# Recommendation tower: twelve embedding tables picked by matmul in pairs, instead of nine singly

### Which function is being tuned?

```python
e = jnp.stack([tbl_0[ids[:, 0]], ..., tbl_26[ids[:, 26]]], axis=1)   # 512 x 27 x 128, f32
z = einsum('bnd,bmd->bnm', e, e)[:, i, j]                             # i < j: 351 columns
h = jnp.concatenate([z, dense_ctx], axis=1)                           # 512 x 367
h = jnp.maximum(h @ W_top1 + b_top1, 0.0)                             # 367 x 512
h = jnp.maximum(h @ W_top2 + b_top2, 0.0)                             # 512 x 256
y = h @ W_top3                                                        # 256 x 1
```

### What does the change do?

Twelve tables are picked, in six pairs; 15 tables are gathered (60 indirect transfers). Five pairs have 1000 rows, the last pair (tables 0 and 5) 1250, ten on each partition, and is picked in two halves of 256 samples, so that the interaction of chunks 0 and 1 can begin after the first. The ids are loaded once as 12 x 512 and spread over partitions by a matmul (`spread`) and a ScalarE copy. One VectorE instruction makes the one-hots of both tables of a pair; ScalarE makes none. The four `acc` banks take two pairs in turn; `embT` is laid out by sample, then feature. `w1` and `w2` are loaded after the last pick. The interaction goes in quarters, `gram(chunk, region, half)`, placed by hand between the layers and the last pick; the last chunk's last four tables are transposed into two banks, and its layer 1 runs whole, after its move.

```diff
-PICKED = (3, 4, 7, 8, 12, 13, 16, 19, 20)
+HOTBUFS = 10
+PAIR = 2
+SETS = ((3, 4), (7, 8), (12, 13), (16, 19), (20, 26), (0,5))
+PICKED = tuple(t for tables in SETS for t in tables)
...
+            def spread(p):
+                if p >= 1:
+                    pe.wait_ge(s_wanted, p)
+                for t in range(WIDTH[p]):
+                    last = nc.tensor.matmul(wide[:, t, :], chooser[:, FIRST[p] + t, :], ids_f[:, :],
+                                            start=True, stop=True)
+                last.then_inc(s_spread, 1)
...
+            def pick(p):
...
+                for k in range(first, PER_ROW[p]):
+                    pe.wait_ge(s_onehot, HOT[p] + k + 1)
+                    for t in range(WIDTH[p]):
+                        times(high, t, k, False, False)
+                        last = times(low, t, k, False, k == PER_ROW[p] - 1)
+                    last.then_inc(s_used, 1)
...
+            def pick_last(half, k0, k1):
+                p = LASTSET
+                cols = slice(half * (B // 2), (half + 1) * (B // 2))
+                if k0 == 0:
+                    pe.wait_ge(s_pickout, p - 1 + half)
...
+                for k in range(k0, k1):
+                    if half == 0:
+                        pe.wait_ge(s_onehot, HOT[p] + k + 1)
+                    for t in range(WIDTH[p]):
+                        for part in (high, low):
+                            last = nc.tensor.matmul(acc[:, pick_bank(p, t, half), cols], part[:, p % 2, t, k, :],
+                                                    onehot[:, (HOT[p] + k) % HOTBUFS, t, cols],
...
+            for p in range(LASTSET):
+                if p >= 1:
+                    spread(p + 1)
+                pick(p)
+                for n in range(done, WHILE_PICKING[p]):
+                    transposes(n)
...
+            pick_last(0, 0, last_rows)
+            pick_last(1, 0, last_rows // 2)
+            gram(0, 0, 0)
+            pick_last(1, last_rows // 2, last_rows)
+            gram(0, 0, 1)
+            transposes(8)
+            gram(0, 1, 0)
+            gram(0, 1, 1)
+            transposes(9)
+            gram(1, 0, 0)
+            gram(1, 0, 1)
+            gram(1, 1, 0)
+            gram(1, 1, 1)
+            transposes(10)
...
+            layer1(0, h1_order(0))
+            transposes(11)
+            layer2(0, (0, 1))
+            gram(2, 0, 0)
+            layer2(0, (2, 3))
+            gram(2, 0, 1)
+            layer3(0)
+            layer1(1, h1_order(1)[0:2])
+            gram(2, 1, 0)
+            layer1(1, h1_order(1)[2:4])
+            gram(2, 1, 1)
+            layer2(1)
+            transposes(12)
+            layer3(1)
+            transposes(13)
+            layer1(2, h1_order(2)[0:2])
+            transposes(14)
+            layer1(2, h1_order(2)[2:4])
+            last_transposes()
+            layer2(2, (0, 1))
+            gram(3, 0, 0)
+            gram(3, 0, 1)
+            layer2(2, (2, 3))
+            gram(3, 1, 0)
+            gram(3, 1, 1)
+            layer3(2)
+            layer1(3, h1_order(3))
+            layer2(3)
+            layer3(3)
...
+            def one_hot(p, k):      # VectorE
+                n = HOT[p] + k
+                if n >= HOTBUFS:
+                    dve.wait_ge(s_used, n - HOTBUFS + 1)
+                nc.vector.tensor_scalar(onehot[:, n % HOTBUFS, 0:WIDTH[p], :], wanted[:, p % 2, 0:WIDTH[p], :],
+                                        rownum[0 if PER_ROW[p] == PER_ROW[0] else 1][:, k:k + 1],
+                                        None, ALU.is_equal).then_inc(s_onehot, 1)
...
+            def wanted_out(p):      # ScalarE
+                act.wait_ge(s_spread, p + 1)
...
+                nc.scalar.copy(wanted[:, p % 2, 0:WIDTH[p], :], wide[0:PR, 0:WIDTH[p], :]).then_inc(s_wanted, 1)
```

More of the change, by code:

```diff
@@ L71, in dlrm_tower @@
     OB1, OB2 = H1 // P, H2 // P
-    PR = picked[0].shape[0] // PICK_ROWS
+    PR = 125
+    NSETS = len(SETS)
+    LASTSET = NSETS - 1
+    WIDTH = [len(tables) for tables in SETS]
+    FIRST = [sum(WIDTH[:p]) for p in range(NSETS)]
+    PER_ROW = [picked[FIRST[p]].shape[0] // PR for p in range(NSETS)]
+    HOT = [sum(PER_ROW[:p]) for p in range(NSETS + 1)]
+    MOST = max(PER_ROW)
+    SET_OF = [p for p in range(NSETS) for _ in range(WIDTH[p])]
     BLOCKS = P // QUADS
@@ L76, in dlrm_tower @@
     assert D == P and B == CHUNKS * P == BANK and F <= QUAD - DROWS and OB1 == 4 and OB2 == 2
+    assert max(WIDTH) <= PAIR and PER_ROW[LASTSET] <= HOTBUFS
+    assert all(picked[i].shape[0] == PR * PER_ROW[SET_OF[i]] <= EXACT_ROWS for i in range(K))
     LOW = low_columns(F)
@@ L80, in dlrm_tower, with sb @@
     MOVES = -(-LOW // PER_QUADRANT)
-    assert 0 < LOW <= QUADS * PER_QUADRANT and MOVED + LOW <= QUAD and CHUNKS == ROWBUFS + 1
+    assert 0 < LOW <= QUADS * PER_QUADRANT and MOVED + LOW <= QUAD and CHUNKS == ROWBUFS + 1 == 4
     assert w1.shape[1] == TILES
-    GROUPS = [(a, min(a + TGROUP, F)) for a in range(K, F, TGROUP)]
+    LATE = F - QUADS
+    EARLY_GROUPS = -(-(LATE - K) // TGROUP)
+    GROUP_STARTS = [K + -(-(LATE - K) * q // EARLY_GROUPS) for q in range(EARLY_GROUPS + 1)] + [F]
+    GROUPS = list(zip(GROUP_STARTS[:-1], GROUP_STARTS[1:]))
     NG = len(GROUPS)
[L87 to L93, removed]
+    END = CHUNKS * NG - 1
+    LASTC = CHUNKS - 1
+    HALF = (F - LATE) // 2
+    WHILE_PICKING = (1, 3, 5, 6, 8)
+    assert NG == 4 and LOW <= K and max(b - a for a, b in GROUPS) <= TGROUP and NSETS == 6
     with ExitStack() as ctx:
-        def sb(name, shape, dt=F32):
-            return ctx.enter_context(nc.sbuf_tensor(name, shape, dt))
+        def sb(name, shape, dt=F32, within=ctx):
+            return within.enter_context(nc.sbuf_tensor(name, shape, dt))
         def ps(name, shape):
@@ L116, in dlrm_tower @@
         b2_sb = sb("b2_sb", [P, OB2])
-        zero = sb("zero", [P, 1])
+        with ExitStack() as picking:
+            rownum = [sb(f"rownum{p}", [PR, PER_ROW[p]], within=picking) for p in (0, LASTSET)]
+            ids_int = sb("ids_int", [K, B], I32, within=picking)
+            ids_f = sb("ids_f", [K, B], F32R, within=picking)
+            chooser = sb("chooser", [K, K, P], F32R, within=picking)
+            wanted = sb("wanted", [PR, 2, PAIR, B], within=picking)
+            table = sb("table", [PR, TABLEBUFS, MOST, D], within=picking)
+            high = sb("high", [PR, 2, PAIR, MOST, D], F32R, within=picking)
+            low = sb("low", [PR, 2, PAIR, MOST, D], F32R, within=picking)
+            onehot = sb("onehot", [PR, HOTBUFS, PAIR, B], F32R, within=picking)
+        stage = sb("stage", [LOW, 2, LOW, P])
+        w1_sb = sb("w1_sb", [P, TILES, H1])
+        w2_sb = sb("w2_sb", [P, OB1, H2])
         h1 = sb("h1", [P, 2, OB1, P])
@@ L120, in dlrm_tower @@
         y_sb = sb("y_sb", [1, B])
[L122 to L135, removed]
+        acc = ps("acc", [P, 4, BANK])
+        wide = ps("wide", [P, 2, BANK])
+        tp = ps("tp", [P, 2, TGROUP, P])
         s_ids = sem("s_ids")
+        s_idsp = sem("s_idsp")
         s_w1 = sem("s_w1")
+        s_w2 = sem("s_w2")
         s_small = sem("s_small")
@@ L169, in dlrm_tower, with h1_order, h2_bank, y_bank @@
         s_yout = sem("s_yout")
+        def h1_order(c):
+            return (0, 1, 2, 3) if c % 2 == 0 else (2, 3, 0, 1)
         def h1_bank(o):
[L173 to L212, removed]
+            return acc[:, o, 0:P]
+        def h2_bank(c, o):
+            return h1_bank(h1_order(c)[o])
+        def y_bank(c):
+            return h2_bank(c, 0)[0:1]
         def h1_done(c, o):
@@ L220, in h1_left @@
             return 2 * c + h1_order(c).index(o) // 2 + 1
[L222 to L240, removed]
@@ L244, in dlrm_tower, with moved_count, pick_bank, products @@
-        EARLY = (2, 3)
-        LATE = ((CHUNKS * NG - 2, CHUNKS * NG - 1), ())
-        assert NG == 5 and REGIONS == 2
+        def moved_count(c):
+            return 16 * MOVES * (c // 2 + 1)
+        def pick_bank(p, t, half=0):
+            return PAIR * ((p + half) % 2) + t
+        def products(h, columns):
+            return wide[:, h, 0:REGION * columns].rearrange("p (g n) -> p g n", g=REGION)
+        def sample(c, s, g):
+            return c * P + s * BLOCKS + g
+        def of_sample(c, s, g, a, b):
+            return embT[:, sample(c, s, g):sample(c, s, g) + 1, a:b].rearrange("d o t -> d (o t)")
@@ new lines, in emb_out, with end_out, columns_out @@
+        def emb_out(copy, n):
+            c, (a, b) = n // NG, GROUPS[n % NG]
+            return copy(embT[:, c * P:(c + 1) * P, a:b], tp[:, n % 2, 0:b - a, :].rearrange("d t b -> d b t"))
+        def end_out(copy, bank):
+            a = LATE + HALF * bank
+            return copy(embT[:, LASTC * P:(LASTC + 1) * P, a:a + HALF],
+                        tp[:, bank, 0:HALF, :].rearrange("d t b -> d b t"))
+        def columns_out(copy, c, h, s, rows_of, tiles):
+            b0 = s * BLOCKS + h * REGION
+            for j in range(QUADS):
```

(208 more changed lines are left out.)

376 lines of the change are left out of this document (122 added, 254 removed).

### Where does the old version spend its time?

How to read it: one execution, slowest core, us unless ns; L and a number is a source line. 1 busy time by engine, 2 the same in 40 slices (tenths; PEclk the granted TensorE clock), 3 DMA queues, 4 the chain that set the end, 5 groups by cost and what they waited for, 6 DMA issues and landing times.

```text
span 123.4 us, 3514 instructions
## 1 busy us (share of the span) xinstructions
PE 95.1 (77%) x1472; PEld 78.1 (63%) x1472; DVE 65.8 (53%) x178; ACT 62.1 (50%) x145; POOL 77.1 (62%) x80
## 2 busy tenths in 40 slices
PE   4922999594879989296988097999679948678793
PEld 4922768382758657073876076999579928677691
DVE  0065448755798884769059707942496140583212
ACT  0009172919799691949138807832484302572121
POOL 3877888878888888877878787877777750000000
PEclk9996579999999999999999965799999995899999
DMA  1899884858576799842112122221212210000000
GB/s 46 175 266 214 204 243 138 227 161 216 147 230 183 189 233 255 213 153 90 56 48 68 44 72 56 61 59 52 61 51 65 54 64 0 5 8 4 6 0 0
DMA packets 6147, 13.63 MB, mean 110 GB/s; under 512 B 2198, under 2 KB 2458, under 8 KB 6004
## 3 DMA queue, kind: packets, MB, share of 16 engines
q1 hardware_dynamic: 3828, 8.69, 26.1%
q0 software_dynamic: 2304, 4.72, 15.1%
HBM read 13.28 MB, written 0.00 MB: 108 GB/s over the span
## 4 chain that ended last, share of the span: by engine, by line
POOL 60%; issue 19%; PE 8%; DMA 5%; DVE 2%; SPq 2%; POOLq 1%
POOL rows L314 60%; PE hid L370 3%; PE gram L363 2%; DMA rows<-in_tbl_dram,idx 2%; SPq L290 2%; DMA pairs<-stage 2%; DMA idx<-in_ids_dram 1%; DVE pairs L193 1%; PE hid L388 1%; PE acc L370 1%; POOLq L95 1%; DVE stage L195 1%; PE tp L396 1%; PE tp L352 0%; DVE h L482 0%
## 5 line engine op out<-in xcount | busy, mean ns | idle before, releaser
L314 POOL DMA_INDIRECT rows<-in_tbl_dram,idx x72 | 76.2, 1058 | 22.7 <-issue 21.6
L334 PE MATMUL acc<-onehot,high 125*128 125x512 f32 x72 | 29.2, 434 | 12.9 <-issue 5.1
L497 DVE TENSOR_SCALAR onehot<-wanted,rownum 125x512 fp32r<-125x512 int32 x63 | 26.0, 482 | 8.2 <-DMA wanted<-in_ids_picked_dram 8.2
L334 PEld LDWEIGHTS acc<-onehot,high 125*128 125x128 f32 x72 | 13.8, 201 | 20.4 <-ACT onehot L577 6.8
L341 PE MATMUL acc<-onehot,low 125*128 125x512 f32 x72 | 26.3, 412 | 0.0
L193 DVE COPY pairs<-gram 27x64 f32<-27x64 f32 x64 | 13.8, 216 | 14.4 <-PE gram L363 13.5
L363 PE MATMUL gram<-embT 128*27 128x26 f32 x1024 | 15.0, 202 | 7.4 <-issue 3.8
L363 PEld LDWEIGHTS gram<-embT 128*27 128x27 f32 x1024 | 12.7, 115 | 10.1 <-issue 8.7
L193 ACT COPY pairs<-gram 27x64 f32<-27x64 f32 x64 | 13.1, 205 | 11.3 <-PE gram L363 10.3
L501 DVE TENSOR_TENSOR low<-table,high 125x1024 fp32r<-125x1024 f32 x9 | 11.1, 1229 | 13.3 <-ACT high L564 13.3
L564 ACT CAST high<-table 125x1024 fp32r<-125x1024 f32 x9 | 9.4, 1048 | 14.7 <-issue 11.5
(11 more groups left out here) (35 smaller groups left out, 61.1 us busy)
## 6 DMA issues: line engine op xcount, KB each, us to landing
table<-in_tbl_dram SPq DMA_DIRECT2D x9, 448.0 KB
wanted<-in_ids_picked_dram SPq DMA_DIRECT2D x9, 250.0 KB
rows<-in_tbl_dram,idx POOLq DMA_INDIRECT x72, 4.8
w_sb<-in_w_dram SPq DMA_DIRECT2D x1, 1024.0 KB, 14.1
w_sb<-in_w_dram SPq DMA_DIRECT2D x1, 512.0 KB, 8.7
table<-in_tbl_dram SPq DMA_DIRECT2D x9, 52.0 KB
pairs<-in_dense_dram SPq DMA_DIRECT2D x4, 8.0 KB
pairs<-stage SPq DMA_DIRECT2D x4, 4.5 KB
```

What stands on the lines that cost most here:

```text
L314: pool.indirect_dma_start(rows[:, c % ROWBUFS, t, :], None, gathered[t], bass.IndirectOffsetOnAxis(ap=idx[:, c, t:t + 1].bitcast(U32), axi ...
L334: nc.tensor.matmul(acc[i % 2][:, :], high[:, i % 2, k, :], onehot[:, i % 2, k, :], start=(n == 0), stop=False)
L497: nc.vector.tensor_scalar(onehot[:, i % 2, k, :], wanted[:, i % TABLEBUFS, :], rownum[:, k:k + 1], None, ALU.is_equal).then_inc(s_onehot, 1)
```

### How long did it take before?

| | us |
|---|---|
| time, median of 3 (lowest, highest) | 125.13 (123.62, 128.0) |
| the profiled execution's own time | 125.28 |
| its span in the trace | 123.4 |
| TensorE busy / GpSimd busy | 95.1 / 77.1 |
| VectorE busy / ScalarE busy | 65.8 / 62.1 |
| first and last pick matmul start | 11.6, 60.8 |

### What was expected?

The prediction took GpSimd's gathers to bound the kernel before, and TensorE's added work to limit the gain. It summed 67 us to the last pick, 33 us to the last transposes and 19 us of tail to 119 us, range 112 to 126 us.

### What happened to the run time?

Slower: a run takes 7.0% more time than it did.

The kernel after takes 132.72 us (median of 4 runs, 132.59 to 134.34) beside 125.47 us (median of 4, 123.62 to 128.0) for the kernel before: slower by 7.3 us. Some executions of one and the same kernel come out over 1.5% slower than its fastest, and ratios here are taken without them, against the kernel before in the same session: 1.070, 95% interval 1.052 to 1.088. The profiled execution of after took 132.61 us, its span in the trace is 130.8 us; that of before took 125.28 us, with a span of 123.4 us.

The account below looks back on a forecast made before the run.

Parts of the forecast that it names:

- 67 us to the end of the picks: Start to last pick after the change: 212 matmuls worth 49 us, transposes 4.5 us, start 11.6 us, reduced clock 2.5 us.
- 33 us to the last transposes: Between last pick and last transposes after the change: 31 us of TensorE work plus about 2 us of waits.
- 19 us of tail: Behind the last transposes: the old 21.2 us less one layer 1 block pair, plus an eviction now waited for whole.
- In the kernel before, GpSimd sets the pace: Kernel before: 72 gathers run without a gap until 99.4 us, then a 21.2 us tail; 12 fewer save 15 us.
- a sum of matmul durations, 31 us: After the picks: three chunks of interaction, three of layer 1, two of layers 2 and 3, and 26 transposes.
- 2 us of waits: Between last pick and last transposes: TensorE waits about 2 us on evictions and moves.
- VectorE's one-hots of 1024 elements: In the picks: about 0.7 us each, so VectorE needs 8 us a pair beside TensorE's 8.7 us and keeps up.
- 11.6 us as assumed: Start of the picks after the change, taken to be at about 11.6 us as before.
- the 2.5 us allowed for it: In the picks: 2.5 us added for the reduced clock at the start.
- The case named as the strongest way to the other side: Wider one-hots take 1.2 us, a pair costs VectorE 12.3 us, picks end near 88 us, kernel about 139 us.
- took the layer 1 work out of the tail: Tail: one layer 1 block pair that stood in the old 21.2 us is subtracted, giving about 19 us.
- its sum for the slow one-hots: Whole kernel if one-hots stream at the subtraction's rate: picks end near 88 us, total about 139 us.

### Why was the prediction wrong?

The forecast was 119 us, faster; the measurement is 132.7 us, 7% slower than before. The sum had three terms, stretches of the span: 67 us to the end of the picks, 33 us to the last transposes, 19 us of tail. Measured they are 64.8, 42.4 and 23.6 us, so that the first was too long by 2 us and the others too short by 9.4 and 4.6 us; that a time is 1.9 us longer than its span was left out as well.

**Main cause.** The change moves work from GpSimd to TensorE, and the two were level: TensorE had no time to spare. In the kernel before GpSimd issues gathers, 0.3 us apart, until 100 us and the chain of waits gives it 60%, but TensorE waits for rows only 2.1 us in total. When the kernel before was given 60 gathers instead of 72 and nothing else, GpSimd ended 16 us sooner and the time fell from 124.6 to 122.8 us. When the kernel after was given 48 instead of 60, the time stayed (133.0 and 132.7 us). Three more tables on TensorE, on the other side, are paid: with 64 of the last pair's 80 matmuls left out, 7.7 us by their pitch, the span fell by 8.0 us and the median of four runs by 5.8 us. So the gain was bounded by about 3 us, and the cost was the added matmuls less the idle time that the pairs squeeze out of the pick stage.

**The step that failed: "In the kernel before, GpSimd sets the pace", and with it the middle of the sum.** The prediction read the chain that ended last as the only limit. The two engines were level. Having named GpSimd, it put the 41 us that lie in the kernel before between the last pick and the last transposes down to the gathers, and set in their place a sum of matmul durations, 31 us, plus 2 us of waits. That stretch of before was already TensorE's: 32.3 us busy, and of the 8.8 us idle 2.1 us for rows, the rest in its own pauses and in waits for copies out of PSUM. After the change it is 42.4 us: 33.1 us busy, 5.7 us in which the small matmuls of the interaction stop with no wait behind them, 2.6 us for the move of chunk 2. The work was estimated well (31 against 33.1 us); the waits were put at 2 us and are 9.3 us. Part is the change's own: the weights, now loaded behind the last pick, meet the interaction of chunk 1, and with a quarter of their bytes the kernel took 130.1 us, 2.6 us less, of which the trace ties 1.6 us to the load.

**The picks.** Forecast to end at 67 us, they ended at 64.8 us, against 61.2 us before. The mechanism and the pitch held (0.23 us for 512 columns in both kernels, TensorE busy 55.35 of 55.35 us), and so did VectorE's one-hots of 1024 elements: 0.75 us each by the mean and 0.67 us by the pitch within a run (5.39 us for eight) where 0.7 was expected. The first pick came at 9.5 us, not 11.6 us as assumed, and the slow start cost less than the 2.5 us allowed for it. It was not absent: the view gives the picks of after a granted clock of 1.00 from their start, but the rows show the first eight 0.43 us apart and the next eight 0.23 us:

```profile
9.48 3.62 PE L350 MATMUL acc<-onehot,high 125*128 125x512 f32 x8
12.94 2.01 PE L350 MATMUL acc<-onehot,low 125*128 125x512 f32 x8
```

The case named as the strongest way to the other side, one-hots at the subtraction's rate, didn't occur.

**The tail.** Forecast at 19 us, it is 23.6 us, against 21.2 us before. The prediction left out the clock. In the kernel before, half of layer 1 and layer 2 of chunk 2 and a tile of layer 1 of chunk 3 filled the wait for the last move, and the granted clock was 1.00 there and behind it. The prediction took the layer 1 work out of the tail as time saved, though it stood in that wait: from the end of the interaction to the landing of the move it is 7.0 us before and 6.8 us after. After the change TensorE has nothing to do for 6.4 us there, and the 32 matmuls of layer 1 behind it (as the trace counts them) take 6.45 us at a granted clock of 0.56. With idle matmuls in the two waits for moves they take 3.84 us at 1.00, and the kernel 129.2 us, 3.5 us less; the tail is then 21.4 us. The Trainium skill (TensorE: Matmul & The Clock Gate, Part 1) has the array at 1.2 GHz when it has been idle and at 2.4 GHz when busy; the two durations, a factor of 1.7 for the same work, agree with a change between these two levels. Putting back only the early tile left the wait mostly empty and the matmuls slow (24 in 5.49 us); its total was inconclusive.

**What the 7.3 us are.** In spans it is 7.4 us: 3.6 us come from the picks, 1.4 us from the stretch behind them, 2.4 us from the tail. The first is TensorE's added work. The other two together, 3.8 us, are what the idle matmuls in the two waits give back, 3.7 us (1.5 us before the last transposes and 2.2 us behind them), so that with them the kernel is behind the one before by little more than the picks' 3.6 us. In the middle this is in part a balance: the pauses grew from 2.1 to 5.7 us, in part through the weight load, while the waits for rows and for a copy, 4.9 us before, are gone and 26 transposes fewer make room for more of layer 1. What that new order of the layers costs by itself, no run shows: the old order was not tried in the kernel after.

Two figures of the prediction are off by little and decide nothing: the last gather of before starts at 99.7 us, not 99.4 us, and its sum for the slow one-hots (88, 33 and 19 us) gives 140 us, not 139 us.

### What carries over to other kernels?

A chain of waits names one engine, not the only limit: before work is moved off it, read how long the next engine waited for it in total, for the gain may be no more than that; here it was 2.1 us out of a hoped-for 15, and taking the gathers away alone gained 1.7 us. Where a stretch will hold the same work after a change, take its measured length, pauses and all, rather than a sum of instruction times. And when an order is rebuilt, keep independent TensorE work for the waits near the end, because an empty wait of 6 us is paid a second time in the slower clock behind it.

### What did the runs show of the hardware?

- A pause of TensorE with no semaphore behind it falls within the runs of small matmuls in every kernel (3.2, 1.7 and 0.9 us in after), and 27 of 28 such pauses end 1.2 to 1.6 us after a 16 KB block has landed on the DMA queue of the kind "instruction". With a load of 1.5 MB at the same time the first of them was 3.2 us long, with a quarter of the bytes 1.8 us.
- Behind a wait of 2.6 us the 16 matmuls of half a layer 1 (as the trace counts them) took 3.62 us, and 2.05 us where the wait was filled; but in the kernel with fewer picks the same wait of 2.56 us was followed by 2.05 us. Whether such a short wait costs the clock was not the same from one run to the next; the wait of 6.3 to 6.4 us did in all four kernels that had nothing in it (6.36 to 6.75 us for 32 matmuls, 3.84 us where it was filled).
- 256 columns cost half of 512 in the picks (0.12 and 0.23 us from start to start), so that splitting the last pair into halves of the columns added next to no time on TensorE.
